# Moving the split of the turned probabilities behind the next step's first query tile

## What was changed

The two `pT_hi` copies on ScalarE and the two `pT_lo` subtractions on VectorE of a step's probabilities leave the end of the step before. They now stand in the next step behind the hi and lo part of its first query tile. On VectorE in a `refill` step they also stand behind the statistics and the normalising (`normed`); on ScalarE they stand behind the keys, and behind the copy of the output weights where n is 0. In the very last step, which has no next query, they come first. The prologue loses its own four calls.

```diff
 # ScalarE, step
                 if more:
                     k_hi_part(S + 1, G + 1, 1 - n)
                 else:
+                    pT_hi_part(S, 0)
+                    pT_hi_part(S, 1)
                     o_hi_parts(S)
...
                 if more:
                     q_hi_part(S + 1, 0)
+                    pT_hi_part(S, 0)
+                    pT_hi_part(S, 1)
                     if next_kv:
                         wk_hi_part(G + 1)
...
                     swap_sum(S + 1)
-                    pT_hi_part(S + 1, 0)
-                    pT_hi_part(S + 1, 1)
...
             swap_sum(0)
-            pT_hi_part(0, 0)
-            pT_hi_part(0, 1)
 # VectorE, step
                 if not more:
+                    pT_lo_part(S, 0)
+                    pT_lo_part(S, 1)
                     o_lo_parts(S)
...
                 if refill is not None:
                     normed(refill)
                 if more:
+                    pT_lo_part(S, 0)
+                    pT_lo_part(S, 1)
                     q_lo_part(S + 1, 1)
...
                 y_sum(3)
-                if more:
-                    pT_lo_part(S + 1, 0)
-                    pT_lo_part(S + 1, 1)
-                else:
+                if not more:
                     xT_lo_parts(refill)
...
             turn_probs(0, 1)
-            pT_lo_part(0, 0)
-            pT_lo_part(0, 1)
```

## The computation

```python
x = x + xattn(layernorm(x), ctx, Wq, bq, Wkv, bkv, Wo, bo)
#   q = (query @ Wq + bq);  k, v = split(kv @ Wkv + bkv)
#   attn = softmax(q k^T * 128**-0.5) over 64 keys;  o = attn v;  o @ Wo + bo
x = x + layernorm(x) @ (W * mask).T
```

## Baseline

| | |
|---|---|
| median time | 1122.41 us |
| the profiled execution | 1122.0 us, span 1120.2 us |
| TensorE (PE) busy | 1075.8 us, 96% |
| VectorE (DVE) busy | 798.8 us, 71% |
| ScalarE (ACT) busy | 546.0 us, 49% |
| GpSimd (POOL) busy | 245.3 us, 22% |
| chain that ended last | PE 86%, DVE 10%, ACT 2% |

### Profiler output for the unedited kernel

The page is one execution under the profiler, slowest core; times in us unless marked ns, Lnnn a source line. Parts: engine busy times, 40 slices in busy tenths (PEclk is TensorE's granted clock), DMA queues, the critical chain, the costliest instruction groups (busy, mean ns, idle before and its releaser), DMA issues.

```text
span 1120.2 us, 15375 instructions
## 1 busy us (share of the span) xinstructions
PE 1075.8 (96%) x5568; PEld 898.9 (80%) x5568; DVE 798.8 (71%) x1366; ACT 546.0 (49%) x1060; POOL 245.3 (22%) x198
## 2 busy tenths in 40 slices
PE   5899999999999999978999999999999999997898
PEld 4778888888888888867788888888888888886787
DVE  6876666677676666697878676666667676668884
ACT  4564646454453646445554544645454544544410
POOL 3360404031130404032143120404030120403000
PEclk9999999999999999998999999999999999999999
DMA  6530302011020203002532020302011030201024
GB/s 206 179 94 1 94 0 82 12 42 52 0 94 0 94 0 137 13 11 85 170 113 95 1 94 0 94 0 94 0 47 47 0 94 0 84 0 39 1 75 150
DMA packets 49894, 66.93 MB, mean 60 GB/s; under 512 B 4176, under 2 KB 22096, under 8 KB 49872
## 3 DMA queue, kind: packets, MB, share of 16 engines
q1 hardware_dynamic: 49872, 66.64, 18.2%
HBM read 60.34 MB, written 6.29 MB: 59 GB/s over the span
## 4 chain that ended last, share of the span: by engine, by line
PE 86%; DVE 10%; ACT 2%; issue 1%; DMA 1%; POOL 0%; SPq 0%; ACTq 0%; DVEq 0%
PE ps L843 74%; PE ps L886 5%; PE ps L897 4%; PE ps L855 1%; PE ps L877 1%; DVE scoresT L675 1%; DVE probs L678 1%; DVE stats L611 1%; DVE probs L704 1%; DVE x_stage L640 1%; DMA wkv_stage<-wkv 1%; DVE row_max L680 1%; DVE acc L730 1%; DVE o_lo L594 0%; DVE q_lo L595 0%
## 5 line engine op out<-in xcount | busy, mean ns | idle before, releaser
L303 POOL TENSOR_TENSOR wo_lo<-wo_stage,wo_hi 128x512 fp32r<-128x512 f32 x64 | 81.3, 1303 | 682.3 <-ACT wo_hi L382 682.3
L843 PE MATMUL ps<-xT_hi,wq_hi 128*128 128x512 f32 x512 | 203.1, 397 | 1.8 <-DVE k_both L595 1.8
L843 PE MATMUL ps<-wo_hi,o_hi 128*128 128x512 f32 x512 | 199.9, 390 | 1.3 <-DVE o_lo L594 1.3
L843 PE MATMUL ps<-wo_lo,o_hi 128*128 128x512 f32 x512 | 199.8, 390 | 0.0
L843 PE MATMUL ps<-xT_lo,wq_hi 128*128 128x512 f32 x512 | 199.6, 390 | 0.0
L843 PE MATMUL ps<-wo_hi,o_lo 128*128 128x512 f32 x512 | 199.3, 389 | 0.0
L843 PE MATMUL ps<-xT_hi,wq_lo 128*128 128x512 f32 x512 | 199.2, 389 | 0.0
L595 DVE SCALAR_TENSOR_TENSOR q_lo<-ps,bias_now,q_hi 128x512 fp32r<-128x512 f32 x128 | 95.5, 750 | 133.6 <-ACT q_hi L382 133.5
L675 DVE TENSOR_TENSOR scoresT<-ps,scoresT 64x512 f32<-64x512 f32 x128 | 87.9, 687 | 93.4 <-ACT scoresT L382 91.4
L382 ACT ACTIVATE q_hi<-ps,bias_now 128x512 fp32r<-128x512 f32 x128 | 88.0, 689 | 117.9 <-PE ps L843 117.9
L843 PEld LDWEIGHTS ps<-xT_hi,wq_hi 128*128 128x128 f32 x512 | 96.2, 188 | 24.9 <-DVE k_both L595 2.0
(11 more groups left out here) (90 smaller groups left out, 1882.5 us busy)
## 6 DMA issues: line engine op xcount, KB each, us to landing
wo_stage<-wo SPq DMA_DIRECT2D x16, 1024.0 KB, 5.4
wq_stage<-wq SPq DMA_DIRECT2D x15, 1024.0 KB, 5.7
wkv_stage<-wkv SPq DMA_DIRECT2D x32, 256.0 KB, 5.0
acc<-x SPq DMA_DIRECT2D x4, 1024.0 KB, 5.7
x_stage<-x SPq DMA_DIRECT2D x3, 1024.0 KB, 7.0
wo_stage<-ctxT SPq DMA_DIRECT2D x8, 256.0 KB, 6.8
ctx_stage<-ctxT SPq DMA_DIRECT2D x8, 256.0 KB, 3.7
out<-acc SPq DMA_DIRECT2D x2, 1024.0 KB, 5.2
```

What stands on the lines that cost most here:

```text
L303: return nc.gpsimd.tensor_tensor(lo, stage, f32(hi), ALU.subtract)
L843: mm = nc.tensor.matmul(o, a, b, start=(3 * n + i == 0), stop=(3 * n + i == last))
```

## Timing with the edit

New time over old: 1.0024, so close to no change.

Twelve executions of the changed kernel have a median of 1125.27 us, twelve of the kernel before 1121.82 us. The ratio is 1.0024, with a 95% interval of 1.0013 to 1.0034. The profiled execution took 1123.52 us with a span of 1121.7 us. TensorE is still 96% busy, VectorE rose from 798.8 to 825.6 us and GpSimd from 245.3 to 259.0 us, with the same number of instructions.

The account below looks back on a forecast made before the run. TensorE, busy 96% of the span, was taken to bound the kernel. Terms of -2.4, -0.5 and +2.4 us, with half a microsecond for collisions, summed to no change: 1122.6 us predicted, range 1119.6 to 1127.0.

Parts of the forecast that it names:

- The ordinary steps give nothing: 27 ordinary steps: the low split ends later, 0.5 to 1.2 us before the first attention product, still in time; no gain.
- The strongest slower way that was named: 14 ordinary steps loading output weights: split meets GpSimd's subtractions, attention waits 0.4 us in each, giving about 1128 us.
- The first step gains 0.5 us: First step: new order fills ScalarE's idle time but lets attention start later; minus 0.5 us.
- The late step loses 2.4 us: Last but one step of second half: split follows statistics and normalising, delaying attention and scores; plus 2.4 us.
- The first half gains 2.4 us: Last two steps of first half: TensorE's stalls for normalised input each shrink by about 1.2 us; minus 2.4 us.
- the 0.5 us set aside for collisions: Allowance in the whole kernel's sum: half a microsecond lost to collisions.
- Within 0.2%: Whole kernel: time changes by no more than 0.2% either way; chance 0.45.

## Looking back

### Why the prediction was only partly right

**The cause.** In the traces the difference lies in three places; the other steps together take 849.98 us against 849.96. Cut at the score products, the traces give +3.5 us from the last but one step of the second half to the end, +3.1 us in the first step and -3.5 us in the last two steps of the first half: +3.2 us, beside a measured +2.7 us (+1.5 to +3.8). Putting the split of the last but one step alone back into its old place made the kernel 1118.64 us, faster than before (ratio 0.9974, interval 0.9963 to 0.9985); putting back the first step's alone gave 1122.76 us, 2.5 us less than the changed kernel; putting back both gave 1118.87 us (0.9967, 0.9955 to 0.9979), no more than the late one alone, so that the terms add is not shown by the medians. The largest single loss is therefore the split that now stands behind the statistics and the normalising of that late step.

**"The ordinary steps give nothing": right.** TensorE's period stays 31.46 us. The strongest slower way that was named, a collision of the split with GpSimd in 14 of them, does happen: the two low splits take 3.42 us there instead of 1.27. But they end about 0.5 us before the attention, so it costs nothing.

**"The first step gains 0.5 us": the failed step.** It lost 3.1 us. The order was read rightly: ScalarE does use its idle time, and the step shrinks from 30.35 to 28.87 us when GpSimd is kept out of the way. What was missed is that ScalarE then also hands the output weights to GpSimd 5 us earlier, and that GpSimd's subtractions fall on the split, which stands in no slack here. The two pieces took 3.27 us instead of 1.29, TensorE's wait grew from 1.37 to 3.90 us, and the granted clock behind it was 0.55 for 5 us. With GpSimd held until the split was done, the pieces took 1.28 us, the wait 2.02 us, the clock stayed at 1.00, and the whole kernel took 1122.14 us. How much the clock adds varies: another trace with the same instructions in this step lost 1.7 us there instead of 3.1. The prediction had counted the collision in the ordinary steps, where it does no harm, and not in this one.

The Trainium skill, "SBUF — State Buffer", section "Who interferes with whom", says that a VectorE instruction with two inputs in SBUF contends with a GpSimd instruction that reads SBUF, and that VectorE instructions with at most one SBUF input outside its two-port modes do not contend. The traces agree: the split, with two SBUF inputs, goes from 1.28 to 3.27 us under GpSimd, while the query's low part, which has one input in PSUM, takes 0.75 us beside the same kind of GpSimd work (430.97 us in the changed kernel) and 0.75 us without it (439.56 us in the kernel before).

**"The late step loses 2.4 us": right in kind, too small.** Attention was put near 1028 us and the scores at 1035.5 to 1037 us, on the time axis of the kernel before. The steps of the changed trace just before it lie 2.0 us earlier, so that its 1027.39 and 1036.10 us are 1029.4 and 1038.1 us on that axis: the scores lose 3.8 us. The forecast's own row already leads there: the normalising, from 1026.04 us for 3.83 us, less the 1.27 us of the split that no longer stands ahead of it, plus half the split for its first piece, ends at 1029.2 us and not at 1028. The rest is the clock: TensorE's new wait is 8.45 us against old ones of 1.80 and 4.19 us, and 1.5 us are lost to a granted clock of 0.52 behind it (8.71 us from attention to scores instead of 7.19 in an ordinary step). The last step gives a little back, and +3.5 us are left at the end.

**"The first half gains 2.4 us": right in kind, too small.** 1.2 us were forecast for each of its last two steps; they gained 1.6 and 1.9 us. VectorE does reach the statistics 1.2 us earlier in the first of them, as counted. TensorE's wait there fell from 9.38 us to 4.66 us and three of 0.3 us, but more than half of that fall is no gain: the normalising took 5.72 us instead of 1.92, the transposes followed it piece by piece, and it ended 1.9 us earlier. In the second step the wait fell from 2.48 to 1.25 us, as counted. The surplus there is the clock: behind the shorter wait it stayed at 1.00, the 16 transposes took 2.00 us instead of 3.42, and in the kernel before it was 0.89 from 545 to 560 us.

**The sum.** -2.4 - 0.5 + 2.4 + 0.5 = 0 was forecast; -3.5, +3.1 and +3.5 came, +3.2 us before rounding. That the range held the time is in part luck: the first half and the late step were each forecast 1.1 us too small, with opposite signs, so that only the first step's error of 3.6 us, less the 0.5 us set aside for collisions, is left. "Within 0.2%" was missed by a little (0.24%, interval 0.13 to 0.34%).

### What to carry to other kernels

An operation that is moved within a loop body must be checked where the loop is left and entered, since those steps have other neighbours: here 27 of 32 steps did not notice, the very last changed by 0.3 us, and the other four made the difference. When an engine is freed early, follow what it releases: here a copy that ended 6 us sooner started another engine 5 us sooner, and that may be the one whose work stretches the operation on the critical path. Price a stall of TensorE with what the clock does behind it, not only with its length.

### What was not expected of the hardware

Nearly the same wait of TensorE can be followed by a full or by a lowered clock. Behind 3.66 and 3.90 us of waiting for the same split it was 0.88 and 0.55 over 5 us, and behind 1.99 and 2.00 us 1.00 and 0.72 over 6 us; this moves a step by 1 to 2 us between executions of the same instructions. GpSimd pays for the collision too: its 64 subtractions of output weights took 1303 ns each before and 1500 ns after.
